# Experts of a mixture layer: weights stationary in pieces of 128 columns, gathered rows moving

## What was changed

Gate and up are made with a piece of 128 weight columns stationary and the gathered rows moving: 24 matmuls with 128 moving columns in place of 6 with 512. Their results have the hidden index on the partitions, which the down product needs, and the four fp32 turns are left out. `hid_h` and `hid_l` are made from `hid` in SBUF and no longer from PSUM. The down product keeps its 12 matmuls and gets two PSUM buffers. In the other layers, the separate semaphores of small chains (`eps_added` and the like) are merged into the chain's own counter; one of these is shown.

```diff
-                dve.tensor_scalar(var_eps[:, b, :], mean_var[:, b, 1:2], EPS, None, ALU.add).then_inc(eps_added, 1)
+                dve.tensor_scalar(var_eps[:, b, :], mean_var[:, b, 1:2], EPS, None, ALU.add).then_inc(norm_steps, 1)
...
-                pool.wait_ge(eps_added, t + 1)
+                pool.wait_ge(norm_steps, 3 * (t + 1))
...
-    hid_h, hid_l = (m.sb(n, [P, 2, CH, P], BF16) for n in ("hid_h", "hid_l"))
+    hid_h, hid_l = (m.sb(n, [P, 2, I], BF16) for n in ("hid_h", "hid_l"))
...
-    ps_y, ps_h = banks[0], (banks[2], banks[1])
+    ps_y = (banks[0], banks[2])
...
             for part, out, made, used in ((0, ps_g[k % 2], gate_made, silu_done),
                                           (W_UP, ps_u[k % 2], up_made, hid_done)):
                 if k >= 2:
                     pe.wait_ge(used, k - 1)
-                three(out[:], xT[:, k % 3, 0], xT[:, k % 3, 1], bass.ds(first[k] + part, I),
-                      True, True).then_inc(made, 1)
-        if live(s, 2, NB):
-            k = s - 2
-            pe.wait_ge(hid_done, k + 1)
-            if k >= 2:
-                pe.wait_ge(low_done, k - 1)
-            for i in range(CH):
-                mm = pe.transpose(ps_h[k % 2][:, i * P:(i + 1) * P], hid[:, k % 2, i * P:(i + 1) * P], c.ident[:])
-            mm.then_inc(hid_turned, 1)
+                for i in range(CH):
+                    cols, hidden = bass.ds(first[k] + (part + i * P), P), out[:, i * P:(i + 1) * P]
+                    pe.matmul(hidden, w_h[:, cols], x_h, start=True, stop=False)
+                    pe.matmul(hidden, w_h[:, cols], x_l, start=False, stop=False)
+                    mm = pe.matmul(hidden, w_l[:, cols], x_h, start=False, stop=True)
+                mm.then_inc(made, 1)
         if live(s, 3, NB):
             k = s - 3
+            y_ps = ps_y[k % 2][:, 0:D]
             pe.wait_ge(low_done, k + 1)
-            if k >= 1:
-                pe.wait_ge(y_copied, k)
+            if k >= 2:
+                pe.wait_ge(y_copied, k - 1)
             for i in range(CH):
-                mm = three(ps_y[:, 0:D], hid_h[:, k % 2, i], hid_l[:, k % 2, i],
-                           bass.ds(first[k] + (W_DOWN + i * P), P), i == 0, i == CH - 1)
+                cols = bass.ds(first[k] + (W_DOWN + i * P), P)
+                h_h, h_l = (half[:, k % 2, i * P:(i + 1) * P] for half in (hid_h, hid_l))
+                pe.matmul(y_ps, h_h, w_h[:, cols], start=i == 0, stop=False)
+                pe.matmul(y_ps, h_h, w_l[:, cols], start=False, stop=False)
+                mm = pe.matmul(y_ps, h_l, w_h[:, cols], start=False, stop=i == CH - 1)
             mm.then_inc(down_made, 1)
...
-            act.wait_ge(hid_turned, k + 1)
+            act.wait_ge(hid_done, k + 1)
             if k >= 2:
                 act.wait_ge(down_made, k - 1)
-            act.copy(hid_h[:, k % 2].rearrange("p c n -> p (c n)"), ps_h[k % 2][:]).then_inc(high_done, 1)
+            act.copy(hid_h[:, k % 2], hid[:, k % 2]).then_inc(high_done, 1)
...
             if k >= 2:
-                dve.wait_ge(hid_turned, k - 1)
+                dve.wait_ge(low_done, k - 1)
             dve.tensor_tensor(hid[:, k % 2], gate[:, k % 2], ps_u[k % 2][:], ALU.mult).then_inc(hid_done, 1)
...
-            dve.tensor_tensor(hid_l[:, k % 2].rearrange("p c n -> p (c n)"), ps_h[k % 2][:],
-                              hid_h[:, k % 2].rearrange("p c n -> p (c n)"), ALU.subtract).then_inc(low_done, 1)
+            dve.tensor_tensor(hid_l[:, k % 2], hid[:, k % 2], hid_h[:, k % 2], ALU.subtract).then_inc(low_done, 1)
```

More of the change, by code:

```diff
@@ L233, in causal_attention @@
     raw_in = [m.sem(f"raw_in{k}") for k in range(UN)]
-    (w_qkv_in, w_og_in, bv_turned, b_out_done, w_high_done, w_low_done, norm2_steps, eps2_added,
+    (w_qkv_in, w_og_in, bv_turned, b_out_done, w_high_done, w_low_done, norm2_steps,
      rstd2_done, z2_done, z2_turned, z2_copied, high_done, low_done, logits_made, logits_copied) = (m.sem(n) for n in (
         "w_qkv_in", "w_og_in", "bv_turned", "b_out_done", "w_high_done", "w_low_done", "norm2_steps",
-        "eps2_added", "rstd2_done", "z2_done", "z2_turned", "z2_copied", "high_done", "low_done", "logits_made",
+        "rstd2_done", "z2_done", "z2_turned", "z2_copied", "high_done", "low_done", "logits_made",
         "logits_copied"))
-    (v_cleared, norm_steps, eps_added, rstd_done, z_done, xc_turned, xc_copied, qkv_made,
+    (v_cleared, norm_steps, rstd_done, z_done, xc_turned, xc_copied, qkv_made,
      qk_copied, v_copied, k_widened, scores_done, peaks_done, below_done, probs_done,
      probs_turned, probsT_copied, pv_done, rsum_done, o_done, o_turned, oT_copied, out_made,
-     x_done, context_steps, context_eps_added, context_rstd_done, z_stored) = (m.sem(n) for n in (
-        "v_cleared", "norm_steps", "eps_added", "rstd_done", "z_done", "xc_turned",
+     x_done, context_steps, context_rstd_done, z_stored) = (m.sem(n) for n in (
+        "v_cleared", "norm_steps", "rstd_done", "z_done", "xc_turned",
         "xc_copied", "qkv_made", "qk_copied", "v_copied", "k_widened",
@@ L246, in causal_attention @@
         "probsT_copied", "pv_done", "rsum_done", "o_done", "o_turned", "oT_copied",
-        "out_made", "x_done", "context_steps", "context_eps_added", "context_rstd_done", "z_stored"))
+        "out_made", "x_done", "context_steps", "context_rstd_done", "z_stored"))
     def tiles(array, first, count):
@@ L354, in vector @@
                 t, b = s, s % 2
-                dve.wait_ge(norm_steps, 2 * t + 1)
+                dve.wait_ge(norm_steps, 3 * t + 1)
                 dve.bn_aggr(mean_var[:, b, :], stats[:, b, :]).then_inc(norm_steps, 1)
-                dve.wait_ge(norm_steps, 2 * (t + 1))
-                dve.tensor_scalar(var_eps[:, b, :], mean_var[:, b, 1:2], EPS, None, ALU.add).then_inc(eps_added, 1)
+                dve.wait_ge(norm_steps, 3 * t + 2)
+                dve.tensor_scalar(var_eps[:, b, :], mean_var[:, b, 1:2], EPS, None, ALU.add).then_inc(norm_steps, 1)
             if live(s, 5):
                 t, b, kt = s - 5, (s - 5) % 2, (s - 5) % UN
-                dve.wait_ge(norm2_steps, 2 * t + 1)
+                dve.wait_ge(norm2_steps, 3 * t + 1)
                 dve.bn_aggr(mean_var2[:, kt, :], stats2[:, b, :]).then_inc(norm2_steps, 1)
-                dve.wait_ge(norm2_steps, 2 * (t + 1))
-                dve.tensor_scalar(var_eps2[:, b, :], mean_var2[:, kt, 1:2], EPS, None, ALU.add).then_inc(eps2_added, 1)
+                dve.wait_ge(norm2_steps, 3 * t + 2)
+                dve.tensor_scalar(var_eps2[:, b, :], mean_var2[:, kt, 1:2], EPS, None, ALU.add).then_inc(norm2_steps, 1)
             if live(s, 8):
@@ L407, in vector @@
         dve.wait_ge(context_steps, 2 * NT)
-        dve.tensor_scalar(context_var[:], context_mv[:, :, 1], EPS, None, ALU.add).then_inc(context_eps_added, 1)
+        dve.tensor_scalar(context_var[:], context_mv[:, :, 1], EPS, None, ALU.add).then_inc(context_steps, 1)
     def gpsimd(pool):
@@ L432, in gpsimd @@
                 t, b, kt = s - 5, (s - 5) % 2, (s - 5) % UN
-                pool.wait_ge(eps2_added, t + 1)
+                pool.wait_ge(norm2_steps, 3 * (t + 1))
                 pool.tensor_tensor(rstd2[:, kt, :], var_eps2[:, b, :], c.half_pow[:, 0:1],
@@ L437, in gpsimd @@
                 c.routing_constants(pool)
-        pool.wait_ge(context_eps_added, 1)
+        pool.wait_ge(context_steps, 2 * NT + 1)
         pool.tensor_tensor(context_rstd[:], context_var[:], c.half_pow[:, 0:NT], ALU.pow).then_inc(context_rstd_done, 1)
@@ L788, in experts @@
     hid = m.sb("hid", [P, 2, I])
-    hid_h, hid_l = (m.sb(n, [P, 2, CH, P], BF16) for n in ("hid_h", "hid_l"))
+    hid_h, hid_l = (m.sb(n, [P, 2, I], BF16) for n in ("hid_h", "hid_l"))
     y = rows_blk[:].bitcast(F32)
-    ps_y, ps_h = banks[0], (banks[2], banks[1])
+    ps_y = (banks[0], banks[2])
     ps_x, ps_g, ps_u = banks[3], banks[4:6], banks[6:8]
-    (x_turned, xT_copied, gate_made, up_made, silu_done, hid_done, hid_turned, high_done,
+    (x_turned, xT_copied, gate_made, up_made, silu_done, hid_done, high_done,
      low_done, down_made, y_copied, y_stored) = (m.sem(n) for n in (
-        "x_turned", "xT_copied", "gate_made", "up_made", "silu_done", "hid_done", "hid_turned", "high_done",
+        "x_turned", "xT_copied", "gate_made", "up_made", "silu_done", "hid_done", "high_done",
         "low_done", "down_made", "y_copied", "y_stored"))
@@ L826, in tensor @@
     def tensor(pe, s):
[L827 to L830, removed]
         if live(s, 0, NB):
@@ L842, in tensor @@
             k = s - 1
+            x_h, x_l = xT[:, k % 3, 0], xT[:, k % 3, 1]
             pe.wait_ge(xT_copied, k + 1)
@@ L910, in vector @@
             dve.wait_ge(down_made, k + 1)
-            dve.tensor_copy(y[:, k, :], ps_y[:, 0:D]).then_inc(y_copied, 1)
+            dve.tensor_copy(y[:, k, :], ps_y[k % 2][:, 0:D]).then_inc(y_copied, 1)
     stage = Stage()
@@ L961, in perceiver @@
```

(46 more changed lines are left out.)

## The program it belongs to

```python
top_v, top_i = jax.lax.top_k(logits, K)          # K = 2 of E = 8
probs = jax.nn.softmax(top_v.astype(jnp.float32), axis=-1).astype(logits.dtype)
...
def body(acc, ws):
    wge, wue, wde, we = ws                       # 512x128, 512x128, 128x512
    hidden = jax.nn.silu(x_flat @ wge.T) * (x_flat @ wue.T)
    return (acc + we[:, None] * (hidden @ wde.T), None)
...
x = x + jnp.tanh(g_ffn[0]) * _L0_ffn_ref(_layernorm(x, axis=-1), ...)
```

## Where the time went without the edit

| what | value |
|---|---|
| time, median of 3 runs | 423.56 us (422.82 to 426.23) |
| span of the profiled execution, slowest core | 421.1 us |
| its other cores | 416.8 to 420.9 us |
| TensorE matmul busy | 328.1 us, 78% |
| VectorE busy | 297.4 us, 71% |
| ScalarE busy | 259.3 us, 62% |
| GpSimd busy | 203.2 us, 48% |
| mean granted TensorE clock | 0.905 |
| first gathered row turned by TensorE, from the start of the span | 118.2 us |
| last expert result copied by VectorE | 181.4 us |

### Its profile

The page is one execution under the profiler, slowest core; times in us unless marked ns, Lnnn a source line. Parts: engine busy times, 40 slices in busy tenths (PEclk is TensorE's granted clock), DMA queues, the critical chain, the costliest instruction groups (busy, mean ns, idle before and its releaser), DMA issues.

```text
span 421.1 us, 8359 instructions; the slowest of 8 cores (416.8 to 421.1 us)
## 1 busy us (share of the span) xinstructions
PE 328.1 (78%) x2735; PEld 222.8 (53%) x2735; DVE 297.4 (71%) x696; ACT 259.3 (62%) x676; POOL 203.2 (48%) x225
## 2 busy tenths in 40 slices
PE   0377998971179999915779999999999999989652
PEld 0234565551147777711446666667666766657531
DVE  3169996888838878723567777778898787775564
ACT  1236665554335666503689897896979798876332
POOL 4165575437163334016846575765667455430230
PEclk9988998985569999975899999999999999999875
DMA  7302212147122222010000000000000000000000
GB/s 165 147 0 59 85 53 91 48 115 237 57 45 53 57 51 47 26 31 12 15 0 15 0 15 2 14 1 15 2 5 16 2 9 1 2 8 3 6 6 19
DMA packets 12190, 16.13 MB, mean 38 GB/s; under 512 B 1923, under 2 KB 9222, under 8 KB 12150
## 3 DMA queue, kind: packets, MB, share of 16 engines
q1 hardware_dynamic: 8790, 12.07, 9.6%
q0 software_dynamic: 1248, 2.56, 3.1%
q10 hardware_dynamic: 2112, 0.99, 1.0%
HBM read 13.05 MB, written 2.56 MB: 37 GB/s over the span
## 4 chain that ended last, share of the span: by engine, by line
PE 45%; ACT 16%; issue 12%; DVE 11%; POOL 9%; DMA 5%; ACTq 1%; POOLq 0%; DVEq 0%
PE bank L1269 4%; ACT probs L1085 4%; PE bank L828 4%; PE bank L829 4%; POOL perceiver_rnorm L1047 4%; PE bank L830 4%; PE bank L1306 4%; DMA gate_cols<-gates 3%; ACT perceiver_q_diag L1070 3%; POOL attention_k_wide L418 3%; PE bank L856 2%; PE bank L1227 2%; PE bank L519 2%; PE bank L1207 2%; ACT perceiver_squares L1096 2%
## 5 line engine op out<-in xcount | busy, mean ns | idle before, releaser
L1047 POOL TENSOR_TENSOR perceiver_rnorm<-perceiver_square_sums,half_pow 128x8 f32<-128x8 f32 x48 | 82.9, 1736 | 43.0 <-DVE perceiver_square_sums L1190 42.7
L1190 DVE TENSOR_REDUCE perceiver_square_sums<-perceiver_squares 128x8 f32<-128x512 f32 x48 | 31.5, 681 | 32.0 <-ACT perceiver_squares L1096 28.1
L1085 ACT ACTIVATE probs<-bank,perceiver_neg_peak 128x128 f32<-128x128 f32 x128 | 45.7, 374 | 0.4
L808 POOL DMA_INDIRECT experts_rows_blk<-z_out,row_of x23 | 22.2, 963 | 36.2 <-PE bank L838 25.8
L1306 PE MATMUL bank<-perceiver_kT,perceiver_q_diag 128*128 128x128 f32 x256 | 35.4, 281 | 4.0 <-ACT probs L1085 3.5
L1169 DVE SCALAR_TENSOR_TENSOR perceiver_qk_n<-perceiver_rnorm,bank 128x512 f32<-128x512 f32 x48 | 31.8, 680 | 8.9 <-POOL perceiver_rnorm L1047 8.9
L1096 ACT ACTIVATE perceiver_squares<-bank 128x512 f32<-128x512 f32 x48 | 27.8, 619 | 14.2 <-PE bank L1197 14.2
L1306 PEld LDWEIGHTS bank<-perceiver_kT,perceiver_q_diag 128*128 128x128 f32 x256 | 31.1, 191 | 7.4 <-issue 6.4
L418 POOL TENSOR_TENSOR attention_k_wide<-attention_kT,head_mask 128x2048 f32<-128x2048 f32 x8 | 28.9, 3610 | 11.4 <-ACT attention_qT L489 11.4
L1195 PE MATMUL bank<-w_h,perceiver_z_h 128*128 128x512 bf16 x80 | 31.7, 396 | 2.2 <-POOL perceiver_z_l L1041 2.2
L1196 PE MATMUL bank<-w_l,perceiver_z_h 128*128 128x512 bf16 x80 | 31.6, 395 | 0.0
(11 more groups left out here) (250 smaller groups left out, 908.4 us busy)
## 6 DMA issues: line engine op xcount, KB each, us to landing
attention_raw<-split_w SPq DMA_DIRECT2D x16, 480.0 KB, 3.8
sorted_y<-experts_rows_blk SPq DMA_DIRECT2D x23, 64.0 KB, 1.6
ternary_raw<-tern_w SPq DMA_DIRECT2D x1, 768.0 KB, 6.2
z_out<-z_rows SPq DMA_DIRECT2D x8, 64.0 KB, 2.8
perceiver_w_out<-perc_out SPq DMA_DIRECT2D x1, 512.0 KB
out<-xres SPq DMA_DIRECT2D x8, 64.0 KB, 1.6
xres<-x ACTq DMA_DIRECT2D x1, 448.0 KB, 8.7
ctx_rows<-ctx ACTq DMA_DIRECT2D x1, 448.0 KB, 13.6
```

Of the source, the lines that this page charges most:

```text
L1047: pool.tensor_tensor(rnorm[:, b], square_sums[:, b], c.half_pow[:, 0:8], ALU.pow).then_inc(rnorm_done, 1)
L1085: act.activation(probs[:, b, u], ps_s[:, u * P:(u + 1) * P], ACT.Exp, bias=neg_peak[:, b, u:u + 1], accum_out=sums[:, b, u:u + 1]).then_in ...
L1190: dve.reduce_sum(square_sums[:, b], squares[:, b].rearrange("p (h d) -> p h d", d=D1), AX.X).then_inc(reduced, 1)
```

## On the chip

Slower: a run takes 4.2% more time than it did.

The changed kernel takes 441.02 us (440.53 to 441.42), the one before 423.98 us beside it. The ratio is 1.0416, with a 95% interval of 1.0371 to 1.046: 17 us slower, where 7.6 us less were forecast.

What follows compares the result with a forecast made beforehand. TensorE was taken to bound the experts' stage: 2.52 us a block, less 0.44 for the turns, plus 0.04 for rounding, gives 2.12. 19 of 23 blocks gain 0.40 us, 7.6 us: 423.56 becomes 416.0 us, range 412.5 to 420.0.

Steps and rivals of the forecast that it cites:

- four fp32 turns: Experts' stage, TensorE: the turns hold it 0.44 us a block, are on the path, and the change removes that time.
- the price of a short matmul: Gate and up on TensorE: 24 short matmuls at 55 ns make about 1.32 us, as six of 512 columns do.
- The way to the other side: Gate and up: TensorE's issue lags at 80 ns a matmul, 0.6 us more a block, about 428 us; chance 0.05.
- VectorE, forecast to hold about four early blocks: Experts' stage, 131 to 141 us: VectorE needs 2.45 us a block, so about 4 of 23 blocks gain next to nothing.
- Its subtraction: VectorE in the experts' stage: the subtraction, 694 ns from PSUM, may get a little shorter from SBUF.

## Looking back

### Why the prediction was wrong

**The main cause.** The changed kernel is slower because TensorE's sequencer, which reads its instructions and works out the weights' addresses in registers, now sets the pace of the experts' stage in place of the matrix array. The reason is the number of address calculations among short matmuls, 12 pairs of address instructions a block (one pair for each group of three matmuls) where the kernel before had 6: with the addresses written as constants and nothing else changed, the kernel took 414.89 us in place of 441.02, and a block 2.12 us in place of 3.31; with registers kept but 3 address pairs a block in place of 12, it took 416.64 us; with 12 further calculations a block it took 476.69 us, 0.121 us for each. What isn't separated is whether the arithmetic or the reading of the added instructions takes that time.

**The step that failed.** The prediction took the price of a short matmul from the twelve down matmuls of the kernel before, 0.055 us each although each loads new weights, and put 24 more at that price, 1.32 us. It put the work on their addresses at nothing. The price was right for the array and for the weight loads, as the run with constants shows (0.055 us between matmuls all through the block). It was wrong for the addresses. The down matmuls of before stood behind six matmuls of 512 columns, 1.3 us of array time with two address pairs in them, and four fp32 turns with none. That the four pairs of the down part cost nothing in that place was confirmed by giving the kernel before constant addresses: 0.9989 of its time (0.9955 to 1.0023). The reading that fits all runs is that the sequencer had a lead there, and the pairs were paid out of it. One core of the changed kernel shows the same when the granted clock rises: at 0.50 (1.2 GHz) a group of three took 0.32 us without a gap, the first three groups at 1.00 took 0.17 us each, and in the next block's gate a group took 0.24 us. The change cut the long matmuls into short ones and doubled the pairs, so at full clock the lead was gone, and even the down matmuls, whose number, shape and address work are the same, slowed from 0.165 to 0.24 us a group.

**The sum as it came out.** Twelve groups at 0.237 us (0.079 us a matmul) are 2.84 us where the array needs 2.0; the rest of the block, the turns of the gathered rows and the waits and addresses at the borders of the parts, takes 3.31 - 2.84 = 0.47 us where it needs 0.11. That is 1.2 us over the array's 2.12, and 0.8 us over the 2.52 of before. On the median core the stage grew from 63.0 to 78.5 us, by 15.5, where 23 blocks at 0.8 us would be 18. Not every block lost as much: gate and up of the first block, at a granted clock of 0.50, took 2.56 us in both kernels, since there the array is slower than the address work. The remaining 1.5 of the 17 us lie outside the stage: in the profiled execution the slowest core was one whose granted clock was 0.89 in a late stretch in which another core kept 1.00. Such a core isn't peculiar to the change: with the experts' functions put back as they were, one core took 242.3 us behind the stage, at a mean clock of 0.890, where the others took 239.2 to 240.1. Why it happens stays open.

**The way to the other side.** The prediction named it, issue that can't keep up with 24 short matmuls whose addresses come from a register, at 80 ns each and 428 us, and it is what happened, at 79 ns. It was given a chance of 0.05. Its size was too small because it slowed the 24 new matmuls alone: the twelve down matmuls slowed in the same way, 12 x 0.024 = 0.3 us a block, and so did the borders between the parts, by 0.36 us. Together this is 0.65 us, or 15 us in 23 blocks, against the 12 to 13 us that lay between 428 us and the result.

**What was right.** The four fp32 turns were on the path, and dropping them is worth what was said where the sequencer doesn't interfere: 2.12 us a block as forecast, and with constants the kernel gained 1.98% (1.24 to 2.72), about 8.4 us, where 7.6 were forecast. VectorE, forecast to hold about four early blocks, held three at 2.3 to 2.5 us in that run. Its subtraction, which was to get a little shorter from SBUF, took 684 ns in the changed kernel and 712 ns with constants, against 694 before, so nothing came of that. Merging semaphores in the other layers changed nothing: with the experts put back as they were, the kernel took 423.13 us, 0.9989 of before (0.9948 to 1.0031).

**How the pages bear on it.** The Trainium skill, "TensorE: Matmul & The Clock Gate", section "Back-to-back issue gap", gives about 81 ns a matmul as the sustained rate of pairs of weight load and matmul with 128 columns. The changed kernel's 79 ns look like that rule at work, yet with constant addresses the same pairs ran at 55 ns for whole blocks, so here the measurement decides against it as the cause. The Trainium skill, "Perfetto Trace Analysis", section "Sequencer Loop", says that a sequencer reads one instruction after another, pushes those for the engine into a queue and carries out control instructions itself. The runs fit this: in the changed kernel with addresses shared, so that a block needs six pairs, the same instructions had a gap of 0.11 us once and of 0.05 us once, as if the address work delays the matmuls behind it only when the queue has run low.

### What to carry to other kernels

Before long matmuls with register addresses are cut into short ones, count the address calculations and compare their sum with the array time of the whole period; here one more cost 0.12 us when nothing hid it, more than two matmuls of 128 columns at full clock. A cheap price read behind a stretch of long instructions may be paid by that stretch, so take the price of short ones from a place where they run for a whole period. A busy share near 100% on TensorE doesn't say that the array is the limit: look at the distance between starts, since the same 0.22 us row covers a pace of 0.055 and one of 0.12 us.

### What the runs showed of the hardware

One address calculation in TensorE's registers took 0.121 us when nothing hid it, as the difference of two kernels that differ in 276 of them (253 `ISA`, 23 `REGISTER_ALU`); by the blocks' periods it is 0.13 us. Register-addressed operands in themselves were nearly free: 36 a block at 2.14 us against 2.12 us with constants. Address work can be hidden by matmuls that run before it, and not evenly: six pairs a block gave periods of 2.42 and 2.13 us in turn in the same stretch. At a granted clock of 0.50 it was hidden altogether, at 0.107 us a matmul. Weight loads of 128x128 with a row of 98 to 101 ns each stayed hidden behind matmuls that followed at 55 ns.
